# Softmax column sums over the partitions from two float16 parts

### What does this kernel compute?

```python
scores = jnp.einsum('bhsr,bhlr->bhsl', q_r, k_r)   # 8 batches, 16 heads, 100 queries, 722 keys
attn = jax.nn.softmax(scores, axis=-1)
ctx_c = jnp.einsum('bhsl,bld->bhsd', attn, kv_rope)
```

### What was edited?

The sum over the partitions of the float32 row is no longer one float32 product with ones. VectorE writes the row, times 1024, as float16 into `zh[:, 0]`, and then the remainder, also as float16, into `zh[:, 1]`; `zh` lies in the place of `sums2[:, 1]`, which has been read by then. TensorE multiplies both parts with a float16 matrix of 1/1024 and adds them up in the same PSUM bank. GpSimd fills that matrix once per layer.

```diff
+        zh = Plan(nc, pa.at - 4 * GW, pa.at).put("zh", [P, 2, GW], F16)
...
+            nc.gpsimd.memset(ones_h[:, :], 1.0 / ZSC).then_inc(sem("a_one"), 1)
...
             def softmax_sum(hg, b):
+                pe.wait_ge(sem("a_one"), ly + 1)
                 pe.wait_ge(sem(f"{p}_sum"), B * hg + b + 1)
...
-                nc.tensor.matmul(PS[:, z_bank(b), 0:GW], ones[0:LP, :], sums2[0:LP, 0, :], start=True, stop=True).then_inc(sem(f"{p}_z"), 1)
+                for part in range(2):
+                    mm = nc.tensor.matmul(PS[:, z_bank(b), 0:GW], ones_h[0:LP, :], zh[0:LP, part, :], start=part == 0, stop=part == 1)
+                mm.then_inc(sem(f"{p}_z"), 1)
...
-                    dve.wait_ge(sem(f"{p}_s2"), 2 * B * hg + 2 * b + 2)
-                    nc.vector.tensor_tensor(sums2[0:LP, 0, :], sums2[0:LP, 0, :], sums2[0:LP, 1, :], ALU.add).then_inc(sem(f"{p}_sum"), 1)
+                    dve.wait_ge(sem(f"{p}_s2"), 4 * (B * hg + b) + 2)
+                    nc.vector.tensor_tensor(sums2[0:LP, 0, :], sums2[0:LP, 0, :], sums2[0:LP, 1, :], ALU.add).then_inc(sem(f"{p}_s2"), 1)
+                    dve.wait_ge(sem(f"{p}_s2"), 4 * (B * hg + b) + 3)
+                    nc.vector.tensor_scalar(zh[0:LP, 0, :], sums2[0:LP, 0, :], ZSC, None, ALU.mult).then_inc(sem(f"{p}_s2"), 1)
+                    dve.wait_ge(sem(f"{p}_s2"), 4 * (B * hg + b) + 4)
+                    nc.vector.scalar_tensor_tensor(zh[0:LP, 1, :], sums2[0:LP, 0, :], ZSC, zh[0:LP, 0, :],
+                                                   ALU.mult, ALU.subtract).then_inc(sem(f"{p}_sum"), 1)
```

More of the change, by code:

```diff
@@ L77 @@
 HSC = 2.0 ** -5
+ZSC = 2.0 ** 10
 NEG = -1e30
@@ L252, in build @@
         aT_sb = pa.put("aT_sb", [P, D])
+        ones_h = pa.put("ones_h", [P, P], F16)
         tails = (aT_sb, hn[0])
@@ L1436, in column_sums @@
                     nc.vector.tensor_tensor(sums2[0:LP, :, :], sb[0:LP, 0:2, :], sb[0:LP, 2:4, :], ALU.add).then_inc(sem(f"{p}_s2"), 1)
-                    dve.wait_ge(sem(f"{p}_s2"), 2 * B * hg + 2 * b + 1)
+                    dve.wait_ge(sem(f"{p}_s2"), 4 * (B * hg + b) + 1)
                     nc.vector.tensor_tensor(sums2[0:LP, :, :], sums2[0:LP, :, :], sb[0:LP, 4:6, :], ALU.add).then_inc(sem(f"{p}_s2"), 1)
-                    dve.wait_ge(sem(f"{p}_s2"), 2 * B * hg + 2 * b + 2)
-                    nc.vector.tensor_tensor(sums2[0:LP, 0, :], sums2[0:LP, 0, :], sums2[0:LP, 1, :], ALU.add).then_inc(sem(f"{p}_sum"), 1)
+                    dve.wait_ge(sem(f"{p}_s2"), 4 * (B * hg + b) + 2)
[5 more added lines that the diff above has]
+                                                   ALU.mult, ALU.subtract).then_inc(sem(f"{p}_sum"), 1)
                 def inverse(b):
```

### What does the profiler show before the change?

The page is one execution under the profiler, slowest core; times in us unless marked ns, Lnnn a source line. Parts: engine busy times, 40 slices in busy tenths (PEclk is TensorE's granted clock), DMA queues, the critical chain, the costliest instruction groups (busy, mean ns, idle before and its releaser), DMA issues.

```text
span 3510.7 us, 43050 instructions
## 1 busy us (share of the span) xinstructions
PE 3428.3 (98%) x16460; PEld 1797.5 (51%) x16461; DVE 1636.3 (47%) x1981; ACT 863.9 (25%) x1256; POOL 737.8 (21%) x706
## 2 busy tenths in 40 slices
PE   7999999999999889999999999999999999999999
PEld 4565565566456433333333346556565564554554
DVE  8763464565456441111111147446255365661651
ACT  2330131032023211111111125335153252220110
POOL 4200500410220012212222211000000002880860
PEclk9999999999999989999999999999999999999999
DMA  7631131132124196899888975446355251430420
GB/s 219 228 103 47 61 95 47 68 100 65 49 60 132 60 375 209 302 380 313 295 300 300 366 256 173 129 137 181 102 161 151 87 159 55 151 136 3 159 90 38
DMA packets 93172, 556.63 MB, mean 159 GB/s; under 512 B 11304, under 2 KB 11440, under 8 KB 74992
## 3 DMA queue, kind: packets, MB, share of 16 engines
q1 hardware_dynamic: 58432, 445.28, 35.7%
q0 software_dynamic: 31392, 93.76, 10.3%
q10 hardware_dynamic: 3216, 15.68, 1.6%
HBM read 517.62 MB, written 40.71 MB: 159 GB/s over the span
## 4 chain that ended last, share of the span: by engine, by line
PE 84%; DMA 7%; DVE 3%; ACT 1%; issue 1%; SPq 0%; POOL 0%; POOLq 0%; DVEq 0%; ACTq 0%
PE PS L968 15%; PE PS L2282 10%; PE PS L1951 10%; PE PS L1115 9%; PE PS L925 8%; PE PS L2308 5%; PE PS L1975 5%; PE PS L954 4%; DMA W<-in_W 4%; PE PS L819 4%; PE PS L836 3%; PE PS L903 2%; DMA acc_d<-ysb,sidxc 2%; PE PS L1051 2%; PE PS L851 2%; PE PS L978 1%
## 5 line engine op out<-in xcount | busy, mean ns | idle before, releaser
L968 PE MATMUL PS<-Sb,kvN 121*128 121x400 f32 (+1 forms) x1536 | 536.7, 499 | 0.0
L1951 PE MATMUL PS<-W,hT 128*64 128x512 f32 x2208 | 503.4, 598 | 11.7 <-DMA W<-in_W 8.8
L968 PEld LDWEIGHTS PS<-Sb,kvN 121*128 121x128 f32 (+1 forms) x1536 | 286.7, 190 | 205.9 <-issue 2.4
L2282 PE MATMUL PS<-xh,wq 128*128 128x400 f16 x2048 | 347.1, 332 | 1.8 <-DVE xh L1347 1.8
L2060 DVE TENSOR_TENSOR gu<-PS,bias 128x512 f32<-128x512 f32 x69 | 47.7, 692 | 628.9 <-PE PS L1951 601.5
L925 PE MATMUL PS<-kvT,wkr 128*128 128x363 f32 x1024 | 340.4, 475 | 0.0
L1115 PE MATMUL PS<-wb,ctxl 128*128 128x512 f32 x768 | 331.0, 592 | 0.0
L2238 POOL TENSOR_SCALAR gtq<-stg,thr 128x1024 f16<-128x1024 f32 x96 | 287.1, 3008 | 170.7 <-DMA stg<-in_F 142.9
L1523 POOL TENSOR_TENSOR qrope<-qrope,rt 128x400 f32<-128x400 f32 x156 | 157.7, 1035 | 719.1 <-DVE rt L1385 712.7
L1951 PEld LDWEIGHTS PS<-W,hT 128*64 128x64 f32 x2208 | 154.8, 137 | 299.1 <-issue 295.8
L2282 PEld LDWEIGHTS PS<-xh,wq 128*128 128x128 f16 x2048 | 200.2, 98 | 148.0 <-DVE xh L1347 2.3
(11 more groups left out here) (292 smaller groups left out, 3775.5 us busy)
## 6 DMA issues: line engine op xcount, KB each, us to landing
W<-in_W SPq DMA_DIRECT2D x98, 2048.0 KB, 12.4
stg<-in_F SPq DMA_DIRECT2D x32, 1536.0 KB, 6.4
kvT<-kvT_d SPq DMA_DIRECT2D x64, 726.0 KB, 4.3
kvN<-kvN_d SPq DMA_DIRECT2D x64, 726.0 KB
absin<-in_F POOLq DMA_DIRECT2D x48, 512.0 KB, 4.0
hn<-in_F POOLq DMA_DIRECT2D x48, 512.0 KB, 4.6
wb<-in_WB SPq DMA_DIRECT2D x8, 2560.0 KB, 9.7
wc_h<-in_WC SPq DMA_DIRECT2D x32, 576.0 KB, 6.3
```

Source lines behind the costliest of these rows:

```text
L968: mm = nc.tensor.matmul(PS[:, value_bank(b) + dc, 0:GW], kvN[b % 2][0:k, lc, dc * P:(dc + 1) * P], Sb[b % 2][0:k, lc, :], start=lc == 0, s ...
L1951: mm = nc.tensor.matmul(PS[g * BS:(g + 1) * BS, 2 + u % 2, :], hT2[k][:, c, half * BS:(half + 1) * BS], W2[:, q, o:o + N1], start=c == 0, ...
L2282: mm = nc.tensor.matmul(PS[:, 4 * q + 2 * w + half, 0:HALF], wq[q][:, w, c, :], xh[part][:, c, half * HALF:(half + 1) * HALF], start=c == ...
```

### How fast was the old version?

| what | before |
|---|---|
| time, median of 3 | 3514.7 us (3514.16 to 3515.28) |
| span of the profiled execution | 3510.7 us |
| PE busy | 3428.3 us (98%) |
| PEld busy | 1797.5 us (51%) |
| DVE busy | 1636.3 us (47%) |
| ACT busy | 863.9 us (25%) |
| mean granted TensorE clock | 0.993 |
| chain that ended last | PE 84%, DMA 7%, DVE 3% |

### Faster or slower?

About level: a run takes 0.32% more time than it did.

The changed kernel takes 3526.7 us (median of 6 runs, 3523.4 to 3528.1) against 3514.9 us before: a ratio of 1.0032 with a 95% interval of 1.0021 to 1.0043. It is slower by 11.8 us. The span of the profiled execution is 3524.1 us (3510.7 before), at a mean granted TensorE clock of 0.992 (0.993 before).

The account below looks back on a forecast made before the run. TensorE was taken to bound the attention only just, VectorE's loop being almost as long. 18 us lost in 44 passes and 7 us regained in 20 were put at +11 to +15 us: 3528 us predicted, range 3512 to 3542 us.

Parts of the forecast that it names:

- The mechanism: Repeating pass: VectorE's loop is almost as long as TensorE's work; the product's saving is lost in TensorE's wait for the maxima.
- What the products save: TensorE's sum over partitions: one 0.68 us float32 product becomes two float16 of about 0.17 us, saving 0.34 us a pass.
- The cost of the two operations: VectorE ahead of scaling and next maxima: cast 0.37 us, remainder like a 0.57 us addition, with gaps about 1.0 us.
- The slack: VectorE's loop in the repeating pass: 0.35 us waiting for scores plus 0.27 us ahead of the reduction, about 0.62 us.
- The places that keep the saving: The other 20 passes, not bound by VectorE's loop, keep their 0.34 us each: 7 us back.
- 44 passes at 0.4 us: Five passes of each of eight head groups, a sixth in the second layer, each 0.4 us longer: 18 us.
- The other side: Cast and remainder cost at most the 0.62 us slack, TensorE keeps pace: near 3494 us; chance of over 0.2% faster 0.10.

### Why was the prediction right, and which terms were off?

The main cause: the cast to float16 and the remainder stand on VectorE between the column sums and the next pass's maxima, in a loop (maxima, transposes, shift, exponential, sums, scaling, next maxima) that was nearly as long as TensorE's pass. They make that loop 1.01 us longer, its slack was 0.71 us, and the pass went from 17.40 to 17.70 us. The number that shows it is a pair of runs: with a cast and a remainder of the same shapes put behind the maxima (their results unread, the remainder left out of the sum), the kernel took 3496.8 us; with both in the place of the change it took 3526.7 us. The float16 products are not the cause: without the two operations they made the kernel 18.2 us faster.

- **The mechanism was right.** The prediction said that TensorE's saving would be lost in its wait for the maxima, because VectorE's loop is almost as long as the pass. TensorE's wait for the maxima grew from 4.9 us to 24.9 us in the whole run, and with the two operations kept but the float32 product put back, the repeating pass stayed at 17.70 us and the kernel took 3532.0 us.
- **What the products save was right.** Worked out was 0.34 us a pass, 21 us in all (64 x 0.34 is 21.8) if TensorE set the pace everywhere. With the float16 products and no added operations the kernel took 3495.2 us, 18.2 us below the kernel before. What the prediction did not have is a second loop (transposes, values, spread, keys, scores, eviction of the scores, maxima) that takes 17.13 us: with the products alone the repeating pass fell from 17.40 us to that length in the five head groups that run in a hardware loop, by 0.27 us and not 0.34, and with the products moved into this loop it was 17.47 us, with or without the two operations.
- **The cost of the two operations was right.** About 1.0 us was expected, 0.37 us of it for the cast. That size was taken from one instruction of 256 columns at 290 ns; in proportion to the columns it would be 0.45 us, so 0.37 us supposes a part that does not grow with them, and the prediction shows no row for it. The trace has 368 ns for the cast, 576 ns for the remainder, and 1.01 us from the third addition to scaling. The Trainium skill, "VectorE: DVE Perf Modes", section "The perf-mode tier table", says that a float32 operation with one tensor and a scalar runs at twice the rate of one with two tensors when its operands are in SBUF. The trace agrees on the rate, though the cast writes float16: with one tensor it is 290 ns at 256 columns and 368 ns at 400, 0.54 ns a column, with two 575 ns at 400 and some 990 ns at 800, 1.04 ns a column. At 400 columns the times stand at 368 to 575 ns, less than a factor of two.
- **The slack was mis-sized.** Taken was 0.35 + 0.27 = 0.62 us from VectorE's idle times ahead of the maxima and ahead of their reduction, measured are 0.71 us: the two operations put scaling off by 1.01 us and the pass grew by 0.30 us. On VectorE an instruction that waits for nothing starts before the one ahead of it has ended (in the changed kernel scaling starts at 498.57 and lasts 0.98 us, the maximum behind it starts at 499.47), so the idle time in the row is about 0.08 us short of the slack. The pass grew by 0.30 us, not 0.4, and in three of the eight head groups by 0.2 us only.
- **The places that keep the saving were counted too high.** The prediction took 44 passes at 0.4 us (18 us) and gave 20 passes their 0.34 us (7 us). In the trace 44 passes did get longer, by 14.3 us, but only eight places got clearly shorter, by 2.6 us together. Part of the reason is that the second pass of a group holds no sum at all, and the third holds two. The 44 are also not quite those that were meant: the eighth pass got longer in three groups of the second layer, not four, and in the last group of the first layer, there by 1.02 us. The errors partly cancel: 11 us were summed up, 13 us forecast and 12 us measured, so that 3528 us came within 2 us of the measured time is in part luck.
- **The other side did not come, but its number did.** The strongest way to a faster kernel was that both operations fit into the slack, with 3494 us. They did not fit; the cast alone does (remainder left out), and with it the kernel took 3496.4 us. The pass was then 17.13 us, the length of the second loop, and not TensorE's 17.40 - 0.34 = 17.06 us.

The Trainium skill, "Perfetto Trace Analysis", section "Identifying the Most-Contended Engine", says to optimize the engine with the highest occupancy first, and to judge TensorE's headroom by MFU (the share of its peak rate that the products use) and by the busy share of its weight loads, as its matmul share is no good measure. Here TensorE comes ahead of VectorE's 47% by either share, 98% for matmuls and 51% for weight loads, and work taken from it alone did pay, with 18.2 us. What the shares do not show is how long the loop through VectorE is: its 1.01 us a pass cost more than TensorE's 0.34 us gave. The same page, section "Optimization Strategy", also says to look for what blocks the engine in its gaps; in the trace of the changed kernel the gap of 0.43 us ahead of the transposes names the maxima.

### What carries over to other kernels?

An engine that is busy for half the time can be on a loop that is only a few tenths of a microsecond shorter than the pass, so measure that loop's slack (the idle times between its members in one pass) before work is moved to it, and compare it with the added work, not with the engine's busy share. Where work must be added, its place in the instruction order decides: the same two operations cost some 30 us ahead of the maxima and, with nobody reading their results, 2 us behind them. Check a new place against every loop that goes through it: the two products, free of added cost ahead of the transposes, cost 0.34 us a pass behind them.

### What did the runs show that had not been expected?

- A second loop of nearly the pass's length. With the float16 products alone a pass is 17.13 us; with the products behind the transposes it is 17.47 us, with or without the two operations, and the chain then goes from the scores' eviction through the maxima to the transposes. Once the float32 product was gone, this loop and no longer TensorE's work of 17.06 us set the repeating pass in the groups that run in a hardware loop. Further work taken off TensorE outside this loop should then not shorten that pass; no run tried that.
- The same code has different gaps in different head groups. In the changed kernel, in the groups that run in a hardware loop the second maximum starts 1.11 us after the first, in the groups outside one 1.01 us after it. VectorE's timeline, a loop group first, then the last group of the first layer:

```profile
481.77 0.98 DVE L1422 TENSOR_TENSOR mx<-Sb 121x800 f32<-121x800 f32 x1
482.88 0.99 DVE L1425 TENSOR_TENSOR mx<-mx,Sb 121x800 f32<-121x800 f32 x1
...
1076.12 0.98 DVE L1422 TENSOR_TENSOR mx<-Sb 121x800 f32<-121x800 f32 x1
1077.13 0.99 DVE L1425 TENSOR_TENSOR mx<-mx,Sb 121x800 f32<-121x800 f32 x1
```

  That 0.10 us is the difference between passes of 17.70 and 17.60 us after the change: all other distances in a pass of these two timelines agree within 0.01 us. Two waits stand between these instructions, and in the loop they compare with a register; that this is the reason was not tried.
